# Attention heads of a graph network: the weighted sum one step later, and the reciprocals spread by DMA instead of transposes

**Profile.** The page is one execution under the profiler, slowest core; times in us unless marked ns, Lnnn a source line. Parts: engine busy times, 40 slices in busy tenths (PEclk is TensorE's granted clock), DMA queues, the critical chain, the costliest instruction groups (busy, mean ns, idle before and its releaser), DMA issues.

```text
span 1720.1 us, 28535 instructions
## 1 busy us (share of the span) xinstructions
PE 1511.6 (88%) x8508; PEld 932.9 (54%) x8508; DVE 1216.5 (71%) x2906; ACT 1114.4 (65%) x2449; POOL 570.4 (33%) x1130
## 2 busy tenths in 40 slices
PE   6999598998989989999899899899979995699992
PEld 5666344444544444444444444444447774578882
DVE  3343777777778777777777777777645888846676
ACT  3222477777777778777777777777745673467781
POOL 1100334344444344344334344444233551411010
PEclk9999699999999999999999999999966997868885
DMA  8000000000000000000000000000000000000002
GB/s 147 1 1 0 1 1 1 1 1 1 1 1 1 1 1 1 1 1 1 1 1 1 1 1 1 1 1 1 1 1 1 1 1 1 1 1 1 0 2 49
DMA packets 30731, 10.09 MB, mean 6 GB/s; under 512 B 29056, under 2 KB 30080, under 8 KB 30592
## 3 DMA queue, kind: packets, MB, share of 16 engines
q1 hardware_dynamic: 28608, 7.75, 2.4%
q10 hardware_dynamic: 1984, 0.66, 0.2%
HBM read 6.30 MB, written 2.10 MB: 5 GB/s over the span
## 4 chain that ended last, share of the span: by engine, by line
issue 36%; POOL 24%; PE 18%; DVE 6%; ACT 2%; POOLq 0%; DVEq 0%; ACTq 0%
POOL pb L458 7%; POOL pn L459 7%; PE bank L887 7%; PE bank L752 5%; POOL ng L463 5%; POOL rcd L436 4%; PE bank L858 2%; PE bank L857 1%; DVE X L1105 1%; PE bank L866 1%; PE bank L868 1%; DVE mean L1103 1%; DVE X L1124 1%; DVE vare L1110 1%; DVE v_st_all L1131 1%
## 5 line engine op out<-in xcount | busy, mean ns | idle before, releaser
L1318 DVE CUSTOM_DVE_ANT_0 sc<-bank,A 128x512 f32<-128x512 f32 x512 | 332.9, 688 | 204.7 <-PE bank L957 204.2
L691 ACT ACTIVATE pr<-ex,ng 128x512 f32<-128x512 f32 x512 | 366.8, 722 | 134.2 <-POOL ng L463 132.4
L752 PE MATMUL bank<-ident,pr 128*128 128x128 f32 x2560 | 382.0, 290 | 3.4 <-ACT pT_all L671 1.6
L752 PEld LDWEIGHTS bank<-ident,pr 128*128 128x128 f32 x2560 | 289.8, 147 | 155.5 <-issue 98.0
L671 ACT COPY pT_all<-bank 128x512 f32<-128x512 f32 x512 | 275.1, 592 | 119.2 <-PE bank L752 119.1
L1337 DVE SCALAR_TENSOR_TENSOR ex<-sc 128x512 f32<-128x512 f32 x512 | 331.8, 690 | 0.0
L458 POOL TENSOR_SCALAR pb<-mx 128x2 f32<-128x2 f32 x256 | 131.0, 512 | 590.4 <-DVE mx L1318 589.3
L1012 PE MATMUL bank<-pT_all,xd 128*64 128x512 f32 x1024 | 278.6, 621 | 44.1 <-DVE z L1331 42.9
L953 PEld LDWEIGHTS bank<-x_st_all,hr 64*128 64x128 f32 x512 | 48.3, 185 | 213.6 <-issue 205.3
L887 PE MATMUL bank<-hb,pT_all 128*128 128x64 f32 x1024 | 156.1, 307 | 0.4 <-ACT pT_all L604 0.4
L887 PEld LDWEIGHTS bank<-hb,pT_all 128*128 128x128 f32 x1024 | 153.9, 231 | 0.7 <-ACT pT_all L604 0.6
(11 more groups left out here) (168 smaller groups left out, 2274.8 us busy)
## 6 DMA issues: line engine op xcount, KB each, us to landing
G<-in_x_dram SPq DMA_DIRECT2D x4, 512.0 KB, 9.3
X<-in_x_dram SPq DMA_DIRECT2D x4, 512.0 KB, 6.8
out_dram<-X SPq DMA_DIRECT2D x16, 128.0 KB, 2.2
A<-in_adj_dram SPq DMA_DIRECT2D x4, 256.0 KB, 4.5
v_st_all<-in_L_gnn_Wh_dram ACTq DMA_DIRECT2D x4, 128.0 KB, 5.9
wo_all<-in_L_gnn_W_out_dram SPq DMA_DIRECT2D x1, 256.0 KB, 2.9
ex<-in_L_gnn_W_dram ACTq DMA_DIRECT2D x4, 32.0 KB, 7.5
bh_col<-in_L_gnn_bh_dram SPq DMA_DIRECT2D x8, 0.5 KB, 2.1
```

The lines of the kernel that those rows point to most:

```text
L691: act.activation(pr[:, 2 * f + h, :], ex[:, 2 * f + h, :], ACT.Exp, bias=ng2[:, f, h:h + 1], scale=-GROW, accum_out=h_ls[:, i % 2, h, t:t ...
L752: return pe.transpose(to, of, ident[0:parts, 0:parts])
L1318: dve.tensor_tensor_reduce(sc[:, 2 * f + h, :], banks[h][:, :], A[:, t, :], 1.0, LOWEST, ALU.mult, ALU.max, mx2[:, f, h:h + 1]).then_inc(h ...
```

**Starting point.**

| what | value |
|---|---|
| median of 3 runs | 1720.88 us (1712.52 to 1724.06) |
| the profiled execution: its time, its span | 1721.86 us, 1720.1 us |
| busy share of the span | PE 88%, DVE 71%, ACT 65%, POOL 33% |
| 600 to 800 us, busy of 200 us | PE 183.28, DVE 154.02, ACT 149.97, POOL 81.44; granted clock 0.99 |
| the 64 normalising multiplies (L1331): first and last start | 229.5 us, 1247.7 us |
| score product to score product (L953), step 2 to step 2, in a pair with a fold | 704.47 us to 720.81 us |
| one weighted-sum part (L1012, x4) | 1.08 us |
| reciprocal copies: GpSimd L436, ScalarE L700 | 1.08 us, 0.56 us |
| low-part subtraction of the features (VectorE L1304) | 0.68 us |

**Computes.**

```python
def gat_layer(x, graph, W, b):
    h = x @ W                                          # 64 -> 128
    s = jnp.einsum('bnd,bmd->bnm', h, h) * graph       # 512 x 512
    s = jnp.where(s == 0.0, NEG_INF, s)
    a = jax.nn.softmax(s, axis=2)
    return jnp.einsum('bnm,bmd->bnd', a, h) + b
heads = jax.vmap(lambda W, b: gat_layer(flow_x, graph, W, b))(Wh, bh)   # 8 heads
cat = jnp.moveaxis(heads, 0, 2).reshape(B, N, H * D)
x = jax.nn.leaky_relu(cat, negative_slope=0.01)
out = gat_layer(x, graph, W_out, b_out)
return jax.nn.leaky_relu(out, negative_slope=0.01)
```

**Patch.** The weighted sum starts one step later, with one, two, one and no parts in steps 3, 0, 1 and 2. The features of the next pair move from step 0 to step 1 and their low part to step 2, W stays in step 3 with other waits, and the projection moves from step 1 to step 2. The reciprocals are no longer widened by GpSimd, transposed in four parts and copied by ScalarE; one transpose brings the 128 x 8 reciprocals to 8 rows of 128, ScalarE copies these to `rrow`, one DMA writes them to DRAM and two DMAs spread them over 64 partitions each. The transposes of a new batch move from step 10 to step 9 of 16, the fold's copy from 10 to 11, the fold from 14 to 12, and the tail is 13 steps instead of 15. The order of VectorE's operations in a step is changed as well.

```diff
@@ -24,7 +24,7 @@
 LOWEST = -3.0e38
 PAIRS = B * HEADS // 2
 HSTEPS = PAIRS * T
-HTAIL = 15
+HTAIL = 13
 SHRINK = 2.0 ** -40
 GROW = 2.0 ** 40
 
@@ -142,12 +142,13 @@
         rcbc = hb[:, :, :, :].rearrange("p u t d -> p (u t d)")
         pxn = z
         zz = hf
+        rc_rows = nc.dram_tensor("rc_rows", [4, 2, N], F32)
         pb = sb("pb", [P, 2, 2])
         pn = sb("pn", [P, 2, 2])
 
         with ExitStack() as heads_only:
             xd = heads_only.enter_context(nc.sbuf_tensor("xd", [P, 2, T, 2, D], F32))
-            rcd = heads_only.enter_context(nc.sbuf_tensor("rcd", [P, T, 2, D], F32))
+            rrow = heads_only.enter_context(nc.sbuf_tensor("rrow", [2 * T, 2, P], F32))
             gT2 = heads_only.enter_context(nc.sbuf_tensor("gT2", [P, N], F32))
         XT = sb("XT", [P, B * N], F32R)
 
@@ -217,8 +218,9 @@
         h_pt = sem("h_pt")
         h_av = sem("h_av")
         h_rcp = sem("h_rcp")
-        h_rcd = sem("h_rcd")
-        h_rcb_pe = sem("h_rcb_pe")
+        h_rct = sem("h_rct")
+        h_rrow = sem("h_rrow")
+        h_row = sem("h_row")
         h_rcbc = sem("h_rcbc")
         h_pxn = sem("h_pxn")
         h_Z = sem("h_Z")
@@ -335,6 +337,17 @@
                              x[:, t * P:(t + 1) * P, :].rearrange("b p d -> p b d")).then_inc(s_x, 16)
 
 
+            for j in range(PAIRS):
+                sp.wait_ge(h_rrow, j + 1)
+                sp.dma_start(rc_rows[j % 4].rearrange("u (t p) -> (u t) p", p=P),
+                             rrow[:, j % 2, :]).then_inc(h_row, 16)
+                sp.wait_ge(h_row, 16 * (j + 1))
+                if j >= 1:
+                    sp.wait_ge(h_pxn, j)
+                for h in range(2):
+                    sp.dma_start(rcbc[h * D:(h + 1) * D, :], rc_rows[j % 4, h, :].partition_broadcast(D))\
+                      .then_inc(h_rcbc, 16)
+
             for c in range(CHUNKS):
                 sp.wait_ge(s_normed, 3 * CHUNKS + c + 1)
                 for t in range(T):
@@ -427,14 +440,6 @@
                     pool.wait_ge(h_av, 4 * (b - 1))
                 pool.tensor_copy(xd[:, b % 2, :, :, :], X[:, :, b * D:(b + 1) * D].unsqueeze(2)
                                  .to_broadcast([P, T, 2, D])).then_inc(h_xd, 1)
-
-            def copy_reciprocals(j):
-
-                pool.wait_ge(h_rcp, j + 1)
-                if j >= 1:
-                    pool.wait_ge(h_rcb_pe, j)
-                pool.tensor_copy(rcd[:, :, :, :], h_rc[:, j % 2, :, :].rearrange("p u t -> p t u").unsqueeze(3)
-                                 .to_broadcast([P, T, 2, D])).then_inc(h_rcd, 1)
 
             def heads_pool():
                 stage_batch(0)
@@ -461,8 +466,6 @@
                         if g >= 2:
                             pool.wait_ge(h_E, 2 * (g - 2) + 2)
                         pool.tensor_tensor(ng2[:, f, :], pb[:, f, :], pn[:, f, :], ALU.add).then_inc(h_ng, 1)
-                    if t == 2 and 0 <= i - 1 < PAIRS:
-                        copy_reciprocals(i - 1)
                     if g % 16 == 6 and 2 <= g // 16 + 1 < B:
                         stage_batch(g // 16 + 1)
 
@@ -691,29 +694,27 @@
                             act.activation(pr[:, 2 * f + h, :], ex[:, 2 * f + h, :], ACT.Exp,
                                            bias=ng2[:, f, h:h + 1], scale=-GROW,
                                            accum_out=h_ls[:, i % 2, h, t:t + 1]).then_inc(h_E, 1)
-                    if t == 0 and i + 1 < PAIRS:
+                    if t == 2 and 0 <= i - 1 < PAIRS:
+                        act.wait_ge(h_rct, i)
+                        if i - 1 >= 2:
+                            act.wait_ge(h_row, 16 * (i - 2))
+                        act.copy(rrow[:, (i - 1) % 2, :], banks[6][0:2 * T, 0:P]).then_inc(h_rrow, 1)
+                    if t == 1 and i + 1 < PAIRS:
                         features_high(i + 1)
-                    if t == 1 and 0 <= i - 2 < PAIRS:
-                        act.wait_ge(h_rcb_pe, i - 1)
-                        if i - 2 >= 1:
-                            act.wait_ge(h_pxn, i - 2)
-                        act.copy(rcbc, banks[6][:, :]).then_inc(h_rcbc, 1)
-                    if g % 16 == 10:
-                        bg = (g - 26) // 16
-                        if 0 <= bg < B:
-                            act.wait_ge(h_G, 4 * bg + 4)
-                            if bg >= 1:
-                                act.wait_ge(h_gn_pe, bg)
-                            act.copy(gT2[:, :], banks[5][:, :]).then_inc(h_gev, 1)
-                        if g // 16 + 1 < B:
-                            side_high(g // 16 + 1)
-                    if g % 16 == 14:
-                        bg = (g - 30) // 16
-                        if 0 <= bg < B:
-                            act.wait_ge(h_gn_pe, bg + 1)
-                            if bg == 0:
-                                act.wait_ge(s_normed, CHUNKS)
-                            act.copy(G[:, bg * T * D:(bg + 1) * T * D], banks[6][:, 0:T * D]).then_inc(h_gn, 1)
+                    if g % 16 == 11 and 0 <= (g - 27) // 16 < B:
+                        bg = (g - 27) // 16
+                        act.wait_ge(h_G, 4 * bg + 4)
+                        if bg >= 1:
+                            act.wait_ge(h_gn_pe, bg)
+                        act.copy(gT2[:, :], banks[5][:, :]).then_inc(h_gev, 1)
+                    if g % 16 == 9 and g // 16 + 1 < B:
+                        side_high(g // 16 + 1)
+                    if g % 16 == 12 and 0 <= (g - 28) // 16 < B:
+                        bg = (g - 28) // 16
+                        act.wait_ge(h_gn_pe, bg + 1)
+                        if bg == 0:
+                            act.wait_ge(s_normed, CHUNKS)
+                        act.copy(G[:, bg * T * D:(bg + 1) * T * D], banks[6][:, 0:T * D]).then_inc(h_gn, 1)
 
             square(0, 2)
             square(0, 3)
@@ -959,10 +960,8 @@
                     if t == 3 and 0 <= i - 2 < PAIRS:
                         iz = i - 2
                         pe.wait_ge(h_pxn, iz + 1)
-                        pe.wait_ge(h_al, min(iz + 3, PAIRS))
-                        pe.wait_ge(h_xl, min((g + 5) // 16 + 1, B))
-                        if (g - 31) // 16 >= 0:
-                            pe.wait_ge(h_gn, min((g - 31) // 16 + 1, B))
+                        pe.wait_ge(h_al, min(i + 2, PAIRS))
+                        pe.wait_ge(h_rrow, min(i, PAIRS))
                         for h in range(2):
                             rows = slice(h * D, (h + 1) * D)
                             pe.matmul(banks[6 + h][:, :], wm_raw[rows, iz % 4, h * HID:(h + 1) * HID], pxn[rows, :],
@@ -976,44 +975,47 @@
                             for m in range(T):
                                 mm = transpose(banks[2 + h][:, m * P:(m + 1) * P], pr[:, 2 * f + h, m * P:(m + 1) * P])
                             mm.then_inc(h_T, 1)
-                    if t == 0 and i + 1 < PAIRS:
+                    if t == 1 and i + 1 < PAIRS:
                         if i >= 3:
                             pe.wait_ge(h_z, 2 * (i - 2))
                         pe.wait_ge(h_al, i + 1)
                         features(i + 1)
-                    if t == 1 and 0 <= i - 2 < PAIRS:
-                        ir = i - 2
-                        pe.wait_ge(h_rcd, ir + 1)
-                        if ir >= 1:
-                            pe.wait_ge(h_z, 2 * ir)
-                        for tt in range(T):
-                            mm = transpose(banks[6][:, tt * P:(tt + 1) * P],
-                                           rcd[:, tt, :, :].rearrange("p u d -> p (u d)"))
-                        mm.then_inc(h_rcb_pe, 1)
-                    if g % 16 == 10 and g // 16 + 1 < B:
-                        if i - 2 >= 0:
-                            pe.wait_ge(h_rcbc, i - 1)
+                    if g % 16 == 9 and g // 16 + 1 < B:
+                        if i >= 3:
+                            pe.wait_ge(h_z, 2 * (i - 2))
                         sides(g // 16 + 1)
-                    if g % 16 == 14 and 0 <= (g - 30) // 16 < B:
-                        bg = (g - 30) // 16
+                    if t == 2 and 0 <= i - 1 < PAIRS:
+                        pe.wait_ge(h_rcp, i)
+                        if i - 1 >= 2:
+                            pe.wait_ge(h_z, 2 * (i - 2))
+                        if g % 16 == 10 and g // 16 + 1 < B:
+                            pe.wait_ge(h_xl, g // 16 + 2)
+                        if g % 16 == 14 and (g - 28) // 16 >= 0:
+                            pe.wait_ge(h_gn, min((g - 28) // 16 + 1, B))
+                        transpose(banks[6][0:2 * T, 0:P], h_rc[:, (i - 1) % 2, :, :].rearrange("p u t -> p (u t)"))\
+                            .then_inc(h_rct, 1)
+                    if g % 16 == 12 and 0 <= (g - 28) // 16 < B:
+                        bg = (g - 28) // 16
                         pe.wait_ge(h_gev, bg + 1)
-                        pe.wait_ge(h_rcbc, min(i - 1, PAIRS))
```

(55 more changed lines are left out.)

**After the run.** Change in run time: +4.3%.

The kernel after the change takes 1810.33 us (median of 4, 1791.06 to 1836.05) against 1722.47 us before: the ratio is 1.043, with a 95% interval of 1.035 to 1.050. The ratios in this document leave out executions that ran longer at a lower granted clock, two of the four here (0.885 and 0.892 instead of 0.907 and 0.911) and six of the 13 of the kernel before in the experiments, so 1.043 stands for the other two, 1791.06 and 1797.14 us, about 1794. The profiled execution took 1791.06 us, with a span of 1789.3 us against 1720.1.

The account below looks back on a forecast made before the run. TensorE was taken to limit the heads: 6.3, 2.98 and 7.15 us made a plain pair 16.4 against 15.56; with folds and batches the mean was 17.3, so 64 x 1.2 = 75 us more: 1795 us, range 1765 to 1822.

Parts of the forecast that it names:

- W start near 6.3 us: Heads, step 3: W waits for ScalarE's reciprocal-row copy behind the exponentials, starting near 6.3 us after step 2's scores, against 4.97.
- 2.98 us from W to the next scores: Heads, plain pair: the stretch from W to the next scores stays unchanged at 2.98 us.
- 7.15 from there to step 2: Heads, rest of a plain pair: 7.61 us less 0.53 and 0.96, plus 1.03 for one more sum part: 7.15.
- The sum of 16.4 us for a plain pair: Heads, plain pair on TensorE: 6.3, 2.98 and 7.15 us give 16.4 us against 15.56 before.
- VectorE's low-part subtraction: Heads, step 2: this 0.68 us, ahead of the pass feeding the second exponential, moves its end from 5.14 to near 5.75 us.
- no wait for the DMAs: Heads, reciprocal path: the two DMAs have over 10 us before the next multiply, so no wait was expected.
- the weighted sum's wait for the multiply: Heads, TensorE's one gap: it goes, since no weighted sum stands in the step with the normalising multiply.
- a fold at about 2.3 us over a plain pair: Heads, every fourth pair: the fold waits for a copy behind the last exponentials, about 2.3 us each instead of 0.78.
- a new batch at about 1.2 us: Heads, every fourth pair: a new batch was put at about 1.2 us.
- The mean of 17.3 us per pair: Heads, with folds and new batches: mean 17.3 us against 16.16, so 64 x 1.2 = 75 us more.
- a W that never waits: Heads: an early row copy gives 14.9 us per pair with folds and batches, 1640 us total; faster by over 1%: chance 0.07.

**Why the prediction was right, and where its steps missed.**

The main cause of the slowdown: the product with W in step 3 has to wait for ScalarE's copy of the reciprocal row, which stands behind both exponentials of step 2. TensorE idled 100.8 us for that copy. With the copy alone moved ahead of the exponentials, and all the rest of the change kept, the kernel took 1674 us instead of about 1794, between 0.963 and 0.991 of the time before the change, and 0.3 us of the wait were left. The emptied step 2 is the other half: with the copy left late and the weighted sum put back to one part in each step, beginning in step 2, the wait was 19.4 us and the kernel took 1740 us.

- The prediction had W start near 6.3 us after the scores of step 2; it started after 6.11. It had 2.98 us from W to the next scores, which were 3.09, and 7.15 from there to step 2, which were 7.17. The sum of 16.4 us for a plain pair was 16.37 in the trace, against 15.56 before.
- It had VectorE's low-part subtraction (0.68 us), now ahead of the two passes that feed the exponentials, delay them by that much. With the subtraction alone moved behind these passes the pair took 15.79 us, 0.6 less.
- It expected no wait for the DMAs, and none showed. They land in 2.9 us, and the multiply comes over 11 us after their issue.
- It had the weighted sum's wait for the multiply go away: it did, from 42.9 us before to none.
- It put a fold at about 2.3 us over a plain pair, which was somewhat too much: the fold waited 0.9 us for its copy and took 1.10, about 2.0 us.
- It put a new batch at about 1.2 us, from no row. Where the clock stayed full, with the subtraction moved behind the passes, the products with W lay 16.83 us apart over a new batch against 15.79, so it cost 1.0: the transpose of the reciprocals waits for the batch's low part, and that wait largely takes the place of W's. After the change it is 2.4 us each time, 35.6 us in all, where W had waited 29.9 us for the same before. What the price left out is the lower clock behind that wait, shown below.
- The clock was the step left out of the sum. The prediction took every row at the full clock, 0.99 in the heads. After the change it was 0.95. With the subtraction moved behind the passes, on the same 5315 TensorE instructions, it was 0.99 again and the busy time 38.5 us less. By this comparison the 90.1 us that the heads lost are 62.7 us more of idle time, 38.5 us for the clock, and 11.1 us less of work (931.4 to 920.3 at the same clock).
- The mean of 17.3 us per pair was set against 16.16, and the two do not count alike: the 16.16, like the 17.59 (1108.3 / 63) after, holds the last two pairs, whose multiplies lay 12.1 and 6.5 us apart as the work ran out. Four pairs from the middle, one with a fold and one with a new batch, took 65.35 us before (W at 725.78 and 791.13) and 71.29 after (681.56 and 752.85), so a pair rose by 1.5 us and not by 1.2.
- That the total still fell near 1795 us is luck: behind the heads, where nothing was changed, the stage took 451.6 us instead of 472.4 in the profiled executions, at a clock of 0.82 instead of 0.78, an offset that the prediction did not have.
- For a W that never waits the prediction had about 1640 us. With the copy ahead of the exponentials it was 1674. The plain pair fell to 14.22 us, but the mean pair only to 15.41 (971.1 / 63), above the 14.9 supposed; in the profiled execution, the slowest of the four at 1690.63 us, the stage behind the heads also took 489.8 us at a clock of 0.74.

The clock in the pair with a new batch after the change shows in TensorE's timeline:

```profile
730.97 0.27 PE L753 MATMUL bank<-ident,h_rc 128*8 128x128 f32 x1 [2.37 <-DVE x_st_all L1301]
731.17 1.36 PE L1024 MATMUL bank<-hf,wo_all 128*64 128x512 f32 x4
...
732.46 0.79 PE L954 MATMUL bank<-x_st_all,hr 64*128 64x512 f32 x2
...
733.90 1.69 PE L967 MATMUL bank<-z,v_st_all 64*128 64x512 f32 x4
```

Behind the wait of 2.37 us the projection takes 1.36 us instead of 1.08, the scores 0.79 instead of 0.50 and W 1.69 instead of 1.13. TensorE's columns of the same stretches (length, busy time, granted clock, DMA share, GB/s) show the clock directly:

```profile
728.50:731.00 2.50, 0.13 (x2) 1.00 0.00 0
731.00:733.00 2.00, 2.00 (x7) 0.71 0.00 0
733.00:735.50 2.50, 2.50 (x10) 0.55 0.01 2
735.50:738.00 2.50, 2.50 (x18) 1.00 0.29 105
```

The clock is full during the wait, falls in the busy stretch behind it to a mean of 0.55 (0.50 from 732 to 735 us), and is full again from 735.5 us on. The Trainium skill, "TensorE: Matmul & The Clock Gate", section "What's actually happening", has two levels for one core, 1.2 and 2.4 GHz; the 0.50 is the lower one and the 1.00 the upper.

W's own wait shows the same in a plain pair:

```profile
697.93 2.08 PE L967 MATMUL bank<-z,v_st_all 64*128 64x512 f32 x4 [2.10 <-ACT rrow L701]
```

From 697.9 to 700.5 us the clock is 0.50. Of the 48 products with W that waited after the change, 19 took 1.86 us or more instead of 1.13; with the subtraction moved behind the passes, one of the 48 that waited over 1 us did, most of them for 1.5 us. With the copy moved ahead, so that W never waits but a new batch still waits 2.4 us, the heads ran at 0.98 and the busy time was 922.0 us instead of 958.8. So nearly all of the 38.5 us went with W's wait.

What stays open: why the stage behind the heads runs at 0.74 to 0.82 in the profiled executions though its instructions are the same. It was read from one trace of each kernel, so it may differ between executions of one kernel as well, and no run separated it. Also open is why 19 of the waiting products with W ran at the lower clock and the others, behind waits as long, did not.

**What to carry to other kernels.**

When a product must wait for a bank, ask where the copy that empties it stands in the copying engine's own list: a copy of 0.24 us behind two exponentials cost 100.8 us of waiting, and moving it ahead of them turned a kernel 4.3% slower than the one before into one 2.3% faster. Taking work out of a step takes the cover from a wait as well, so set the new start of each product against the latest of its releases, engine by engine, before counting the saved work. Price a recurring wait of TensorE above its length where it lowers the granted clock, but not in proportion to it: here taking away 36 us of idle time took 38.5 us off the busy time, and taking away 100 us took 36.8.

**What the runs showed of the hardware that was not expected.**

Waits of about 2.1 us at W in most pairs and of 2.4 us at each new batch, in a stretch that was otherwise busy, went with a mean granted clock of 0.95. On the same instructions, waits of 1.5 and 1.8 us went with 0.99; the idle time differed by 35.9 us, and the busy time by 38.5 us. With no wait at W and 2.4 us at each new batch it was 0.98, and the busy time was within 2 us of that (922.0 and 920.3), although another 64.5 us of idle time were gone. The length of a single wait does not settle it: the kernel before waited 2.0 us at each of 15 new batches at a mean of 0.99.
